# Attention stage: when sums are copied out, and which PSUM banks the turns and the epilogue use

**Profile.** The page is one execution under the profiler, slowest core; times in us unless marked ns, Lnnn a source line. Parts: engine busy times, 40 slices in busy tenths (PEclk is TensorE's granted clock), DMA queues, the critical chain, the costliest instruction groups (busy, mean ns, idle before and its releaser), DMA issues. The chain is left out here.

```text
span 4150.9 us, 81043 instructions
## 1 busy us (share of the span) xinstructions
PE 3360.8 (81%) x30186; PEld 2140.9 (52%) x30186; DVE 2759.8 (66%) x4317; ACT 2072.9 (50%) x4205; POOL 468.2 (11%) x543
## 2 busy tenths in 40 slices
PE   4956899837528995869999999999999998728995
PEld 2931677617318995524444444434443443318995
DVE  5655466586675555488878887778778771475555
ACT  2725233216304441207777777677767776304441
POOL 0310122123002211300000000000000000002210
PEclk8978899868759997959999999889989998859997
DMA  7424766225203322330001000100000000103323
GB/s 235 140 66 124 81 71 69 29 81 207 88 12 120 111 90 97 138 96 9 9 17 32 9 9 17 28 13 9 17 13 9 5 5 1 41 7 121 114 90 135
DMA packets 219963, 266.03 MB, mean 64 GB/s; under 512 B 18865, under 2 KB 179505, under 8 KB 219441
## 3 DMA queue, kind: packets, MB, share of 16 engines
q1 hardware_dynamic: 208944, 232.96, 21.1%
q0 software_dynamic: 10752, 29.37, 1.9%
HBM read 183.88 MB, written 78.38 MB: 63 GB/s over the span
## 5 line engine op out<-in xcount | busy, mean ns | idle before, releaser
L1778 DVE TENSOR_REDUCE attn_pmax<-attn_psS 128x2 f32<-128x1024 f32 (+3 forms) x1152 | 1289.3, 1136 | 297.6 <-PE attn_psS L1656 140.6
L1750 ACT ACTIVATE attn_prob<-attn_psE 128x512 f32<-128x512 f32 (+3 forms) x2304 | 1169.2, 559 | 442.8 <-PE attn_psE L1686 322.8
L1710 PE MATMUL attn_psO<-attn_prob,causal_values 128*17 128x256 f32 (+1 forms) x8704 | 712.1, 399 | 44.0 <-ACT attn_oT L1762 44.0
L1656 PE MATMUL attn_psS<-causal_K,causal_Q 50*128 50x512 f32 (+3 forms) x2304 | 592.3, 510 | 48.8 <-DVE attn_pmax L1778 22.7
L1686 PE MATMUL attn_psE<-causal_Q,causal_K 50*128 50x512 f32 (+3 forms) x2304 | 523.2, 443 | 40.1 <-ACT attn_prob L1750 38.8
L1656 PEld LDWEIGHTS attn_psS<-causal_K,causal_Q 50*128 50x128 f32 x2304 | 229.2, 196 | 531.6 <-issue 337.9
L1686 PEld LDWEIGHTS attn_psE<-causal_Q,causal_K 50*128 50x128 f32 x2304 | 250.1, 194 | 142.6 <-ACT attn_prob L1750 78.0
L1710 PEld LDWEIGHTS attn_psO<-attn_prob,causal_values 128*17 128x17 f32 x8704 | 150.8, 96 | 300.5 <-ACT attn_prob L1750 142.1
L1621 POOL MEMSET causal_Q<- 2x1024 f32 x64 | 60.5, 945 | 1572.1 <-PE attn_psE L1692 1526.9
L2155 DVE TENSOR_TENSOR favor_a<-favor_psA,favor_mask 128x512 f32<-128x512 f32 x128 | 82.3, 685 | 126.6 <-PE favor_psA L1997 126.6
L637 PE MATMUL top_a_x_psG<-top_a_x_aTp,top_a_x_w1p 128*128 128x320 f32 x768 | 134.7, 311 | 3.0 <-DVE top_a_x_w1p L840 3.0
(11 more groups left out here) (625 smaller groups left out, 5322.9 us busy)
## 6 DMA issues: line engine op xcount, KB each, us to landing
x_normed<-in_L_ffn_w SPq DMA_DIRECT2D x32, 1024.0 KB, 6.2
qk_pairs<-causal_split_parts SPq DMA_DIRECT2D x32, 512.0 KB, 2.7
tokens<-x_normed SPq DMA_DIRECT2D x12, 1024.0 KB, 4.5
x_normed<-expert_outs SPq DMA_DIRECT2D x12, 1024.0 KB, 10.2
qk_parts<-favor_split_parts SPq DMA_DIRECT2D x32, 384.0 KB, 2.7
favor_qs<-qk_parts SPq DMA_DIRECT2D x96, 128.0 KB
favor_ks<-qk_parts SPq DMA_DIRECT2D x96, 128.0 KB
causal_Q<-qk_pairs SPq DMA_DIRECT2D x192, 64.0 KB, 2.3
```

What stands on the lines that cost most here:

```text
L1656: mm = nc.tensor.matmul(psS[:, slot, b, 0:w], Q[n % QR][stack, p, qt * P:(qt + 1) * P], K[stack, ring, p, 0:w], start=True, stop=c < i, sk ...
L1710: mm = nc.tensor.matmul(psO[32 * h:32 * h + DH + 1, q0:q1], V[:, kt, g * G + h, :], prob[:, prob_unit(n, kt) % PR, h, q0:q1], start=(kt == ...
L1750: nc.scalar.activation(prob[:, k % PR, 2 * p + b, q0:QB], psE[:, ones_of[ev][b], q0:QB], ACT.Exp, scale=DH ** -0.5).then_inc(s.st_done, 1)
L1778: nc.vector.tensor_reduce(pmax[:, n % 2, qt * G + 2 * p:qt * G + 2 * p + 2, c], psS[:, slot_of[ev], :, 0:w], AX.X, ALU.max)\
```

**Timings so far.**

| what | value |
|---|---|
| time, median of 3 runs | 4173.71 us (4157.41 to 4179.33) |
| the profiled execution, its own time | 4152.63 us |
| its span | 4150.9 us |
| TensorE (PE) busy | 3360.8 us, 81% |
| VectorE (DVE) busy | 2759.8 us, 66% |
| ScalarE (ACT) busy | 2072.9 us, 50% |
| mean granted TensorE clock | 0.874 of full speed |

**Task.**

```python
# a chain of blocks on x (1, 4096, 256); LN is a normalization over the last axis
x = x + 0.5 * switch_ffn(LN(x));  x = x + favor_attention(LN(x));  x = x + 0.5 * switch_ffn(LN(x))
x = x + 0.5 * top2_ffn(LN(x))
x = x + causal_attention(LN(x))      # the change is here
x = x + 0.5 * top2_ffn(LN(x))

def causal_attention(x, WQ, WK, WV, WO):          # 16 heads of 16
    Q, K, V = split(x @ WQ.T), split(x @ WK.T), split(x @ WV.T)
    scores = where(causal, Q @ K.T / 4, -1e9)
    e = exp(scores - max(scores, axis=-1))
    return merge(e / sum(e) @ V) @ WO.T
```

**Change tried.** The copy of the sums ("out") is planned 4 steps behind the unit's last scores, not 5. Turns no longer use a slot of the maxima but two single banks, and ScalarE copies them in four instructions, not two, counting after each pair. Norms and projections take a slot of the maxima while maxima are left; backs stay in the ring. Behind the last maximum all seven banks form one ring, the products with the values are no longer split in "part" and "pv" and come 3 steps behind the scores, with "out" one step earlier still. The renaming of the PSUM tiles to one tile of seven banks is left out below where nothing else changes.

```diff
@@ -1340,6 +1340,8 @@
 PR = 3
 MAX_SLOTS = 2
 ONES = 3
+ONE_BANKS = (4, 5, 6)
+BANKS = 7
 LEAD_MAX = 72
 PAIR_LOADS = 16 * 2 * len(PART_ROWS)
 
@@ -1500,11 +1502,12 @@
         put(ev)
         _, n, kt, p = ev
         if p == 1:
-            if key_cols(units[n][1], kt) < QB // 2:
+            alone = at_m == len(maxima)
+            if key_cols(units[n][1], kt) < QB // 2 and not alone:
                 after(3, ("part", n, kt))
-            after(4, ("pv", n, kt))
+            after(3 if alone else 4, ("pv", n, kt))
             if kt == TB * (units[n][1] + 1) - 1:
-                after(5, ("out", n))
+                after(3 if alone else 4, ("out", n))
 
     while at_s < len(scores) or later or shared:
         clock += 1
@@ -1523,25 +1526,28 @@
     name = "attn"
     units = attention_units()
     plan = attention_plan(units)
+    in_plan = set(plan)
     max_unit = {ev: n for n, ev in enumerate(e for e in plan if e[0] == "max")}
-    slot_of, slot_before, ones_of, ones_before = {}, {}, {}, {}
-    slot_last, ones_last, ones = [None] * MAX_SLOTS, [None] * ONES, 0
+    banks_of, before = {}, {}
+    last_user = [None] * BANKS
+    slots = ones = 0
     act_done, act_ready = {}, {}
-    done = 0
-    for ev in plan:
-        if ev[0] in ("max", "turn"):
-            slot_of[ev] = len(slot_of) % MAX_SLOTS
-            slot_before[ev], slot_last[slot_of[ev]] = slot_last[slot_of[ev]], ev
-        elif ev[0] in ("score", "norm", "back", "proj"):
-            ones_of[ev] = [(ones + b) % ONES for b in range(2 if ev[0] == "score" else 1)]
-            ones_before[ev] = [ones_last[one] for one in ones_of[ev]]
-            for b, one in enumerate(ones_of[ev]):
-                ones_last[one] = (ev, b)
-            ones += len(ones_of[ev])
+    last_max = max(at for at, ev in enumerate(plan) if ev[0] == "max")
+    for at, ev in enumerate(plan):
+        if ev[0] in ("max", "norm", "proj") and at <= last_max:
+            banks_of[ev] = [2 * (slots % MAX_SLOTS), 2 * (slots % MAX_SLOTS) + 1]
+            slots += 1
+        elif ev[0] in ("score", "turn", "norm", "back", "proj"):
+            ring = ONE_BANKS if at <= last_max else ONE_BANKS + tuple(range(2 * MAX_SLOTS))
+            banks_of[ev] = [ring[(ones + b) % len(ring)] for b in range(2 if ev[0] in ("score", "turn") else 1)]
+            ones += len(banks_of[ev])
+        if ev in banks_of:
+            before[ev] = [last_user[bank] for bank in banks_of[ev]]
+            for b, bank in enumerate(banks_of[ev]):
+                last_user[bank] = (ev, b)
         if ev[0] in ("score", "turn"):
             act_ready[ev] = len(act_ready) + 1
-            done += 2 if ev[0] == "score" else 1
-            act_done[ev] = done
+            act_done[ev] = 2 * len(act_ready)
     pv_unit = {ev: n for n, ev in enumerate(e for e in plan if e[0] == "pv")}
     norm_unit = {ev: n for n, ev in enumerate(e for e in plan if e[0] == "norm")}
     back_unit = {ev: n for n, ev in enumerate(e for e in plan if e[0] == "back")}
@@ -1582,8 +1588,7 @@
         oT = sb("oT", [P, 2, QB])
         rden = sb("rden", [P, TB, G, 1])
         aT = sb("aT", [P, 2, D])
-        psS = ps("psS", [P, MAX_SLOTS, 2, QB])
-        psE = ps("psE", [P, ONES, QB])
+        psS = ps("psS", [P, BANKS, QB])
         psO = ps("psO", [P, QB])
 
         names = " ".join([f"k_in{r}" for r in range(KR)] + [f"q_in{r}" for r in range(QR)])
@@ -1626,15 +1631,12 @@
             def _(pe):
                 for ev in plan:
                     kind, n = ev[0:2]
-                    before = slot_before.get(ev)
-                    if before in max_unit:
-                        pe.wait_ge(s.s_used, max_unit[before] + 1)
-                    elif before in act_done:
-                        pe.wait_ge(s.st_done, act_done[before])
-                    slot, ones = slot_of.get(ev), ones_of.get(ev)
-                    for user, b in (one for one in ones_before.get(ev, ()) if one is not None):
+                    banks = banks_of.get(ev)
+                    for user, b in (one for one in before.get(ev, ()) if one is not None):
                         if user in act_done:
                             pe.wait_ge(s.st_done, act_done[user] - 1 + b)
+                        elif user in max_unit:
+                            pe.wait_ge(s.s_used, max_unit[user] + 1)
                         elif user in norm_unit:
                             pe.wait_ge(s.normed, norm_unit[user] + 1)
                         elif user in back_unit:
...
@@ -1669,7 +1671,7 @@
                             for b in range(2):
                                 at = 64 * b + MAX_ROW
                                 for qt in range(TB):
-                                    mm = nc.tensor.matmul(psS[at:at + 2, slot, p, qt * P:(qt + 1) * P],
+                                    mm = nc.tensor.matmul(psS[at:at + 2, banks[p], qt * P:(qt + 1) * P],
                                                           rows[:, n % RR, qt * G + 2 * p + b, :], identb[:],
                                                           start=True, stop=True)
                         mm.then_inc(s.st_ready, 1)
...
@@ -1683,54 +1685,55 @@
...
                     elif kind in ("part", "pv"):
                         kt = ev[2]
                         g, i = units[n]
+                        halves = ("part", n, kt) in in_plan
                         q0, q1 = key_cols(i, kt), QB // 2 if kind == "part" else QB
-                        if kind == "part" or q0 >= QB // 2:
+                        if halves and kind == "pv":
+                            q0 = QB // 2
+                        else:
                             pe.wait_ge(s.st_done, act_done["score", n, kt, 1])
-                        else:
-                            q0 = QB // 2
-                        if kt == 0 and kind == "part":
-                            if n:
-                                pe.wait_ge(s.out_done, n)
-                            else:
-                                pe.wait_ge(s.o_zero, 1)
+                        first = kt == 0 and not (halves and kind == "pv")
+                        if first and n:
+                            pe.wait_ge(s.out_done, n)
+                        elif first:
+                            pe.wait_ge(s.o_zero, 1)
                         for h in range(G):
                             mm = nc.tensor.matmul(psO[32 * h:32 * h + DH + 1, q0:q1], V[:, kt, g * G + h, :],
                                                   prob[:, prob_unit(n, kt) % PR, h, q0:q1],
-                                                  start=(kt == 0 and kind == "part"),
+                                                  start=first,
                                                   stop=(kt == TB * (i + 1) - 1), skip_group_check=True)
...
@@ -1747,14 +1750,15 @@
                             act.wait_ge(s.pv_done, k - PR + 1)
                         q0 = key_cols(units[n][1], kt)
                         for b in range(2):
-                            nc.scalar.activation(prob[:, k % PR, 2 * p + b, q0:QB], psE[:, ones_of[ev][b], q0:QB], ACT.Exp,
+                            nc.scalar.activation(prob[:, k % PR, 2 * p + b, q0:QB], psS[:, banks_of[ev][b], q0:QB], ACT.Exp,
                                                  scale=DH ** -0.5).then_inc(s.st_done, 1)
                     elif kind == "turn":
                         act.wait_ge(s.st_ready, act_ready[ev])
-                        for b in range(2):
-                            at = slice(64 * b + MAX_ROW, 64 * b + MAX_ROW + 2)
-                            last = nc.scalar.copy(Q[n % QR][at], psS[at, slot_of[ev]])
-                        last.then_inc(s.st_done, 1)
+                        for p in range(2):
+                            for b in range(2):
+                                at = slice(64 * b + MAX_ROW, 64 * b + MAX_ROW + 2)
+                                last = nc.scalar.copy(Q[n % QR][at, p, :], psS[at, banks_of[ev][p], :])
+                            last.then_inc(s.st_done, 1)
                     elif kind == "out":
                         act.wait_ge(s.pv_done, pv_unit["pv", n, TB * (units[n][1] + 1) - 1] + 1)
                         if n >= 2:
...
@@ -1776,7 +1780,7 @@
                         w = QB if c < units[n][1] else (qt + 1) * P
                         dve.wait_ge(s.s_ready, max_unit[ev] + 1)
                         nc.vector.tensor_reduce(pmax[:, n % 2, qt * G + 2 * p:qt * G + 2 * p + 2, c],
-                                                psS[:, slot_of[ev], :, 0:w], AX.X, ALU.max)\
+                                                psS[:, banks_of[ev][0]:banks_of[ev][0] + 2, 0:w], AX.X, ALU.max)\
                             .then_inc(s.s_used, 1)
                     elif kind == "rows":
                         i = units[n][1]
```

(20 more changed lines are left out.)

**Effect.** The edit saved 1.4% of the run time.

| | time, us | runs |
|---|---|---|
| before | 4167.49 median (4157.41 to 4179.33) | 4 |
| changed | 4108.32 median (4095.55 to 4119.66) | 4 |

The ratio is 0.9856, with a 95% interval of 0.9809 to 0.9903: the change makes the kernel 59 us faster. The profiled execution of the changed kernel took 4095.55 us and has a span of 4093.7 us; that of the kernel before took 4152.63 us, less than any of its four timed runs.

The account below looks back on a forecast made before the run. The prediction took TensorE to bound the attention stage, so only its idle time could be won. Terms of -36, -13, +10, -13, +16 and -8 summed to -44 us, mostly reaching the end: 4132 us, range 4095 to 4170.

Parts of the forecast that it names:

- TensorE bounds the stage: Attention stage: TensorE, busy 282.57 of 300 us, sets the pace, so the change can win back only its idle time.
- The copy: Value products' 44.0 us wait for copied sums: copying one step earlier leaves about 8 us, so -36 us.
- The end: Thinner end of the stage: seven banks and whole products save about 8 us of TensorE's idle 15 us per 100.
- The turn: Turns leaving maxima's slots save waits, -13 us; four longer copies holding two of three banks cost +16, 32 turns at 0.5.
- Norms and projections in the slots: Some 44 leave the scores' three-bank ring, about -13 us; taking maxima's slots adds about +10 us of waits on VectorE.
- The way to be slower: Scores stall 2 us at 32 turns, maxima wait 1 us 44 times: 108 us, ending near 4195; chance of slower 0.08.

**Why the prediction came out in its range, and which step was wrong.**

Forecast were 4132 us, 4095 to 4170; measured were 4108.32 us. The direction and the mechanism of the main term were right; the sizes of three terms were wrong and partly cancelled.

The main cause of the gain is the copy of the sums, planned one step earlier: the kernel before with this alone took 4102.09 us against 4172.27, 70 us less. The second is the end, with seven banks and whole products: with this alone it took 4126.73 us, 45 us less. Both together took 4061.0 us against 4167.01, 106 us less. The moved banks, above all the turn in four copies, took part of this back: the change as a whole is 59 us faster. In the profiled stretches of the stage, from the first maximum to the last addition, the three differences are smaller, 47, 26 and 91 us, and that of the whole change is larger, 70 us. Unchanged stages differ by up to 21 us between executions, and that is about the size of what stays open.

**TensorE bounds the stage.** The forecast took TensorE as the bound and its idle time as all that could be won. The first half is right: it is busy 287 of 300 us after. The second is not: in the stretch with maxima its idle time fell by 13 us, and its busy time, for the same work, by 25.5 us (1552.89 to 1527.36), as less of it ran at the lower clock. The forecast had no term for that.

**The copy, forecast -36.** The forecast had the products with the values wait less for the copied sums. That mechanism was right: their wait fell from 44.0 to 11.8 us. The term was too small, 36 us against 70 by the medians and 47 by the profiled stretches, as it counted the wait alone. At most units' ends TensorE was partly idle, and behind such a stretch its granted clock often fell to half; the next products then took about 1.6 times as long (0.79 us for the two of a maximum, not 0.50). With the copy alone changed the clock fell 9 times instead of 22, the time at the lower level went from 198 to 135 us, and the same 15236 matmuls kept TensorE busy 20 us less: about half of the 43 us by which the stretch with maxima got shorter. The other kernels bear this out: in the three with the copy where it was the clock fell 22 to 24 times, in the five with the earlier copy 7 to 12 times.

**The end, forecast -8.** The forecast had seven banks and whole products win back half of TensorE's idle time at the end (15 us per 100). The size was wrong: with the end alone changed the kernel took 45 us less by the medians, and the end itself 99.2 us and not 129.6. The idle time did fall, by 12 us, but the busy time, on which the forecast did not count, fell by 18.5 us: whole products take 1.05 us for what took two times 0.63, and the clock there was 0.95 and not 0.89. The ring of three banks had also held ScalarE up (0.33 us before the exponentials of a score).

**The turn, forecast +3 net (-13 and +16).** This is the step that failed most. The forecast had the turn's move, which brings the row maxima to the query tile through two single banks in four copies, cost about as much as it saves. Putting the turn back into a maxima's slot with two copies, and leaving all else changed, gave 4055.94 us: the move costs about 52 us by the medians, 32 us by the profiled stretches. The saving came (the waits of 9.4 us for these copies and of 7.4 us ahead of the turn are gone), but 36.2 us of new waits came with it. The forecast put the price at 0.5 us a turn, for the longer copies and the two banks that a turn holds meanwhile in a ring of three. With the slot restored and only the four copies kept the kernel took 4096.47 us (ratio 0.9849, against 0.9714 with two copies), so most of the price is that of the copies, and what the banks cost is not told apart from nothing. ScalarE takes 2.35 us for a turn and not 2.04. The next maximum or norm waits for it: TensorE's waits for these copies are 30 us with four and 17 us with two. The clock takes part as well: in one and the same turn it went to 0.50 with four copies and stayed at 1.00 with two, and TensorE's busy time for the same matmuls is 6.8 us longer. These 13 and 7 us make up the 20 us by which the profiled stretches with maxima differ. The 40 us between the two medians they don't explain; the other half stays open.

The Trainium skill, "ScalarE: Activation LUTs", section "What ACT_TABLE_LOAD costs", gives an activation with immediate operands 186 ns and 0.833 ns an element, and an overlap of about 93 ns to activations that follow each other. If these copies cost as much, four of 512 elements would take 0.37 us longer than two of 1024 without the overlap and 0.19 us with it (estimates from that page); the trace shows 0.31 us.

**Norms and projections in the slots, forecast -13 and +10.** The forecast had the scores wait 13 us less for their banks, and the maxima 10 us more for VectorE. The net was small, as forecast, but the two terms were not borne out. With only the banks moved the scores' wait fell by 3.5 us (38.8 to 35.3); of the fall to 23.1 us in the changed kernel 11.4 us lie behind the last maximum, where the seven banks act. The maxima's wait for VectorE rose from 22.7 to 26.9 us, but as much (to 25.8) where only the copy was changed. The net was not measured apart: with these moves and without the turn's 4055.94 us, without either 4061.0 us, with intervals that overlap.

**The way to be slower** had scores stall 2 us at each of 32 turns, and maxima 1 us at each of 44 norms and projections in the slots. Waits at turns were real (36.2 us in all), but the moves took back only about half of a gain that was itself larger than forecast. So it was in part luck that the sum of -44 lay near the measured -59: a copy and an end that were sized too small stood against a turn that was sized too small.

**What to carry to other kernels.**

A short wait that comes back at each unit costs more than its own length where the engine that waits falls to its lower clock behind it; look at the granted clock in slices right behind such a wait before sizing its removal. Do not split a copy that stands in the way of the bounding engine to gain freedom in buffers: each further instruction has a fixed price, here about 0.15 us (2 x 0.578 less 1.005), and four for two took back about 40 of the 106 us by the medians (20 by the profiled stretches). And undo the parts of a joint change one by one: the two fastest kernels here are the changed one without its turn (4055.94 us) and the one with only the earlier copy and the end (4061.0 us), which are not told apart.

**What the runs showed of the hardware that was not expected.**

The granted clock fell though TensorE was never idle for long: in the kernel before it was still busy 0.7 to 2.3 of 2.5 us in the slice of a fall or, where the fall came at a slice's start, in the one ahead. Of the 22 falls in the kernel before, 19 began within 2.5 us of a copy of the sums. Most of them lasted some 7 us. The longest, with the copy alone changed, lasted some 38 us: from 2034.5 to 2072.0 us TensorE was busy 37.50 of 37.50 us at a mean granted clock of 0.52. The spread between executions of one kernel goes with it: the changed kernel's four took 4095.55 and 4098.99 us at a mean clock of 0.881, and 4117.66 and 4119.66 us at 0.875.
